# Four of every 32 gathered columns picked by TensorE and VectorE; experts' pieces spread; bias as three bf16 rows; tail in two parts

## The edit

The gather keeps 28 of 32 columns of a chunk. For the other four the whole node table (20 numbers x 49 blocks per lane) is held in SBUF as three bf16 parts. A matmul with a ones matrix spreads each edge's lane number, VectorE turns it into a one-hot, six bf16 matmuls of 490 columns (two halves of the fields, three parts) bring all 49 blocks' numbers of that lane into PSUM, and VectorE multiplies by a mask of the block and reduces into the ring. This runs three chunks ahead (LEAD), and the first three before the first chunk. The experts' pieces are spread over 30 chunks, one or two behind each. The bias becomes one bf16 matmul over 65 partitions that hold three rows. The second layer's four outputs share two PSUM banks in place of four. ScalarE copies the scores of the next chunk after the pieces rather than before. The tail runs in two halves of the blocks, and the carry row's scatter is issued ahead of the fetch of the ends.

```diff
+    PICKED = 4
+    LEAD = 3
...
+        SPREAD = NCH - 2
...
         def y_slot(t):
-            return p_y[t][:, 0:D]
+            return p_y[t // 2][:, t % 2 * D:(t % 2 + 1) * D]
+
+        def with_t(g, t):
+            return min(t | 1, tiles(g) - 1)
...
         def pieces_after(k):
-            lo = AHEAD + 2 * k if k >= 0 else 0
-            return range(min(lo, len(PIECES) + 1), min(AHEAD + 2 * k + 2 if k >= 0 else AHEAD, len(PIECES) + 1))
+            rest = len(PIECES) + 1 - AHEAD
+            if k < 0:
+                return range(AHEAD)
+            return range(AHEAD + min(rest, rest * k // SPREAD), AHEAD + min(rest, rest * (k + 1) // SPREAD))
...
# GpSimd
-                for c in range(KC):
+                for c in range(KC - PICKED):
                     pool.indirect_dma_start(rec[:, k % RING, c, :], None, node_dram,
...
# VectorE
+            def spread_row(q):
+                at = slice(q * PICKED, (q + 1) * PICKED)
+                shape = [P, PICKED, P]
+                s.did(dve.tensor_tensor(spread_lane, ident[:].unsqueeze(1).broadcast_to(shape),
+                                        lane_of[:, at].unsqueeze(2).broadcast_to(shape), ALU.mult))
+                s.did(dve.tensor_tensor(on_block, lane[:, 0:B].unsqueeze(1).broadcast_to([P, PICKED, B]),
+                                        block_of[:, at].unsqueeze(2).broadcast_to([P, PICKED, B]), ALU.is_equal))
...
+            def lanes_of(q):
+                dve.wait_ge(picked, PER * q + 1)
+                s.step(dve.tensor_scalar(on_lane, p_t[1][:, 0:PICKED * P], node_at[:, 0:1], None, ALU.is_equal))
+                on_by.append(s.n)
+
+            def column(q, j):
+                dve.wait_ge(picked, PER * q + 2 + j)
+                s.step(dve.tensor_tensor(found, out_halves.rearrange("p h (f b) -> p h f b", b=B),
+                                         on_block[:, j].unsqueeze(1).unsqueeze(1).broadcast_to([P, 2, FIELDS, B]), ALU.mult))
+                found_by.append(s.n)
+                s.step(dve.tensor_reduce(rec[:, q % RING, KC - PICKED + j, :].rearrange("p (h f) -> p h f", h=2), found,
+                                         AX.X, ALU.add))
...
             normalize(0)
+            fill_tables()
+            split_bias()
+            spread_row(0)
+            for q in range(LEAD):
+                lanes_of(q)
+                for j in range(PICKED):
+                    column(q, j)
+                spread_row(q + 1)
...
             for k in range(NCH):
...
-                for n in pieces_after(k):
+                ns = list(pieces_after(k))
+                if ns:
+                    expert(ns[0])
+                if picked_in(k):
+                    lanes_of(k + LEAD)
+                for n in ns[1:]:
+                    if picked_in(k):
+                        for i in range(PICKED // 2):
+                            column(k + LEAD, i)
                     expert(n)
+                if picked_in(k):
+                    for i in range(PICKED // 2 if len(ns) > 1 else 0, PICKED):
+                        column(k + LEAD, i)
+                    if picked_in(k + 1):
+                        spread_row(k + LEAD + 1)
...
# TensorE
+            def column(q, j):
+                pe.wait_ge(m_step, on_by[q])
+                if found_at(q, j):
+                    pe.wait_ge(m_step, found_by[found_at(q, j) - 1])
+                for h in range(2):
+                    for n, t in enumerate(tables):
+                        mm = nc.tensor.matmul(out_halves[:, h, :], on_lane[:, j * P:(j + 1) * P], t[:, h, :],
+                                              start=(n == 0), stop=(n == 2))
+                mm.then_inc(picked, 1)
...
-                    nc.tensor.matmul(y_slot(t), ones[0:1, :], b2r[0:1, e, :], start=False, stop=True).then_inc(f_y, 1)
+                    nc.tensor.matmul(y_slot(t), ones_b[0:THIRD, :], b2_parts[0:THIRD, e, :], start=False, stop=True).then_inc(f_y, 1)
...
+            for k in range(NCH):
+                ns = list(pieces_after(k))
+                if ns:
+                    first_half(ns[0])
+                    second_half(ns[0])
+                if picked_in(k):
+                    row(k + LEAD)
+                for n in ns[1:]:
+                    first_half(n)
+                    if picked_in(k):
+                        for j in range(PICKED // 2):
+                            column(k + LEAD, j)
+                    second_half(n)
+                if picked_in(k):
+                    for j in range(PICKED // 2 if len(ns) > 1 else 0, PICKED):
+                        column(k + LEAD, j)
...
# ScalarE
             for k in range(NCH):
-                if k + 1 < NCH:
-                    scores(k + 1)
                 weights(k)
                 lines(k)
                 for n in pieces_after(k):
                     expert(n)
+                if k + 1 < NCH:
+                    scores(k + 1)
```

More of the change, by code:

```diff
@@ L1261, in gps_kernel @@
     adst = part(HEADS * (SLOTS + 1)).rearrange("p (h c) -> p h c", h=HEADS)
+    FIELDS = RW // 2
+    found = part(2 * FIELDS * B).rearrange("p (h f b) -> p h f b", h=2, f=FIELDS)
+    spread_lane = part(PICKED * P // 2).bitcast(BF16).rearrange("p (j m) -> p j m", j=PICKED)
+    on_block = part(PICKED * B).rearrange("p (j b) -> p j b", j=PICKED)
+    ones_b = part(P // 2).bitcast(BF16)
+    table_low = part(FIELDS * B).bitcast(BF16).rearrange("p (h n) -> p h n", h=2)
+    on_lane = kvks[:, 2 * P:2 * P + PICKED * P // 2].bitcast(BF16)
+    lane_of, block_of = before[:], down[:]
+    assert PICKED * NCH <= P
     part = carve(big[:, SLOT_AT:BIG_SIZE], BIG_SIZE - SLOT_AT)
@@ L1337, in _ @@
                 sp.dma_start(W2[:, e], fW2[e].rearrange("(f p) n -> p f n", p=P)).then_inc(f_ld, 16)
-            sp.dma_start(b2r[0:1], fb2.rearrange("(o e) d -> o e d", o=1)).then_inc(f_ld, 16)
+            for n in range(3):
+                sp.dma_start(b2_raw[32 * n:32 * n + 1], fb2.rearrange("(o e) d -> o e d", o=1)).then_inc(f_ld, 16)
             sp.wait_ge(x_out, 16 * (2 + 2 * NG))
@@ L1554, in gps_kernel @@
         adst0 = sb4("adst0", [P, HEADS])
-        ends4 = sb4("t_ends", [P, 4, NV])
-        crow = sb4("t_crow", [P, FW])
-        rowc = sb4("rowc", [P, 3, HE])
+        ends4 = corner[:, 0:4 * NV].rearrange("p (n v) -> p n v", n=4)
+        crow = corner[:, 4 * NV:4 * NV + FW]
+        rowc = up[:, 0:3 * HE].rearrange("p (n w) -> p n w", n=3)
+        table_high = sb4("table_high", [P, 2, 2, FIELDS * B], BF16)
+        tables = (table_high[:, 0], table_high[:, 1], table_low)
         p_t = [c4.enter_context(nc.psum_tensor(f"f_t{j}", [P, 512], F32)) for j in range(2)]
         p_h = [c4.enter_context(nc.psum_tensor(f"f_h{j}", [P, 512], F32)) for j in range(2)]
-        p_y = [c4.enter_context(nc.psum_tensor(f"f_y{j}", [P, 512], F32)) for j in range(TG)]
+        p_y = [c4.enter_context(nc.psum_tensor(f"f_y{j}", [P, 512], F32)) for j in range(TG // 2)]
+        p_out = c4.enter_context(nc.psum_tensor("p_out", [P, 1024], F32))
+        out_halves = p_out[:].rearrange("p (h w) -> p h w", h=2)[:, :, 0:FIELDS * B]
         p_c, p_d = p_t
@@ L1569, in gps_kernel @@
         m_out = [sem4("m_out0"), sem4("m_out1")]
-        t_ends, t_turned, t_arg, t_exp, t_sum, t_back, t_row, t_put, t_carry, t_reach = (
-            sem4(n) for n in ("t_ends_ready", "t_turned", "t_arg_ready", "t_exp_ready", "t_sum_ready", "t_back", "t_row",
-                              "t_put", "t_carry_in", "t_reach_in"))
+        t_ends, t_turned, t_sum, t_back, t_row, t_put, t_carry = (
+            sem4(n) for n in ("t_ends_ready", "t_turned", "t_sum_ready", "t_back", "t_row", "t_put", "t_carry_in"))
+        t_reach = [sem4("t_reach0_in"), sem4("t_reach1_in")]
         s_ld, s_a, s_b = sem4("s_ld"), sem4("s_a"), sem4("s_b")
@@ L1583, in gps_kernel @@
         AHEAD = 4
+        SPREAD = NCH - 2
         HALF = N_SLOT // 2
+        TAIL = (0, B // 2, B)
+        assert TAIL[1] % 2 == 0
         def tiles(g):
@@ L1601, in pieces_after, with picked_in @@
         def pieces_after(k):
-            lo = AHEAD + 2 * k if k >= 0 else 0
-            return range(min(lo, len(PIECES) + 1), min(AHEAD + 2 * k + 2 if k >= 0 else AHEAD, len(PIECES) + 1))
-        assert AHEAD + 2 * NCH >= len(PIECES) + 1
+            rest = len(PIECES) + 1 - AHEAD
+            if k < 0:
+                return range(AHEAD)
+            return range(AHEAD + min(rest, rest * k // SPREAD), AHEAD + min(rest, rest * (k + 1) // SPREAD))
+        def picked_in(k):
+            return k + LEAD < NCH
+        spread_by, on_by, found_by, rec_by, bias_by = [], [], [], [], []
+        picked = sem4("picked_columns")
+        PER = 1 + PICKED
         block = c4.enter_context(nc.Block())
@@ L1674, in _ @@
                                     bounds_check=NP - 1, oob_is_err=False).then_inc(t_put, 16)
[L1676 to L1707, removed]
```

(239 more changed lines are left out.)

154 lines of the change are left out of this document (93 added, 61 removed).

## The program it belongs to

```python
h = (x_flat @ W_gat).reshape(M, HEADS, NUM_EXPERTS)
a_src = (h * att_src).sum(-1)
a_dst = (h * att_dst).sum(-1)
e = jax.nn.leaky_relu(a_src[src] + a_dst[dst], negative_slope=0.2)
e_max = jax.ops.segment_max(e, dst, num_segments=M)
ee = jnp.exp(e - e_max[dst])
denom = jax.ops.segment_sum(ee, dst, num_segments=M)
alpha = ee / (denom[dst] + 1e-16)
agg = jax.ops.segment_sum(h[src] * alpha[:, :, None], dst, num_segments=M).reshape(M, 16) + b_gat
scores = _layernorm(agg, ln_gamma, ln_beta).reshape(M, HEADS, NUM_EXPERTS).mean(1)
topk_s, topk_i = jax.lax.top_k(scores, TOP_K)
w = jax.nn.softmax(topk_s, axis=-1)
for ei in range(NUM_EXPERTS):
    g = jnp.where(topk_i == ei, w, 0.0).sum(-1)
    hh = jax.nn.gelu(x @ W1[ei] + b1[ei], approximate=False)
    out = out + g[..., None] * (hh @ W2[ei] + b2[ei])
```

## The kernel as it stood

| what | before |
|---|---|
| time, median of 3 runs | 3055.07 us (3053.84 to 3055.72) |
| profiled execution: its time, its span | 3054.56 us, 3052.8 us |
| first and last indirect DMA of the edge stream (L1664, 1024 of them) | 1553.8 and 2865.3 us |
| TensorE busy in 1700 to 2000 us, granted clock | 248.83 of 300 us, 0.93 |
| GpSimd busy in 1700 to 2000 us | 228.06 of 300 us |
| last store of the stream's results ends | 2883.3 us (2880.52 + 2.73) |
| fetch of the segments' ends (L1670), 49 indirect DMAs | 46.3 us busy, 32.3 us idle before them |
| adding the expert outputs (L1992) on the chain | from 2989.64 us, 57.50 us |

### Its profile

One profiled execution on the slowest core, in us unless ns is written; L12 is line 12 of the kernel. 1 busy time (PEld: TensorE's weight loads), 2 busy tenths in 40 slices (PEclk: granted clock), 3 DMA queues, 4 the chain that ended last, 5 costly groups with the idle time before them and its releaser, 6 DMA issues.

```text
span 3052.8 us, 26594 instructions
## 1 busy us (share of the span) xinstructions
PE 1957.8 (64%) x6744; PEld 1272.2 (42%) x6744; DVE 1470.8 (48%) x3955; ACT 1008.5 (33%) x2402; POOL 2024.2 (66%) x2096
## 2 busy tenths in 40 slices
PE   1753888888877777775466778878877887700000
PEld 0542555555555555555433445444544544400000
DVE  8997666666667777666402222122122212211229
ACT  8862333343343434623312222222223232300100
POOL 0004777777777777777767777777777777777540
PEclk9765999999978888886577999999999999855555
DMA  3023333333334444444311121211212111211326
GB/s 111 1 61 95 103 104 103 104 104 103 104 107 115 117 113 123 120 118 105 76 35 32 33 39 33 35 33 34 40 33 40 34 33 32 43 25 18 97 47 228
DMA packets 185961, 223.68 MB, mean 73 GB/s; under 512 B 66558, under 2 KB 149719, under 8 KB 185682
## 3 DMA queue, kind: packets, MB, share of 16 engines
q0 software_dynamic: 80000, 130.79, 20.0%
q1 hardware_dynamic: 105810, 91.19, 9.6%
HBM read 172.67 MB, written 49.17 MB: 73 GB/s over the span
## 4 chain that ended last, share of the span: by engine, by line
PE 25%; POOL 10%; DVE 7%; issue 4%; ACT 3%; DMA 1%; DVEq 0%; POOLq 0%; ACTq 0%
PE f_y L1706 11%; PE f_h L1693 10%; POOL big L1664 8%; PE f_y L1708 4%; DVE res L1992 2%; POOL big L1670 1%; DVE m_stream L1870 1%; DVE m_stream L1865 1%; ACT m_stream L1747 1%; ACT L1763 0%; ACT pair L1757 0%; DVE lists L1847 0%; ACT big L1763 0%; ACT m_stream L1740 0%; DVE lists L1862 0%
## 5 line engine op out<-in xcount | busy, mean ns | idle before, releaser
L1664 POOL DMA_INDIRECT big<-node_dram,src x1024 | 992.9, 970 | 319.8 <-issue 311.4
L888 POOL DMA_INDIRECT g_rows<-y_dram,lists x880 | 856.3, 973 | 279.1 <-issue 251.1
L901 PE MATMUL g_sum<-g_rows,g_hot 128*128 128x257 f32 x1760 | 534.5, 456 | 249.4 <-DMA g_rows<-y_dram,lists 248.8
L1022 DVE TENSOR_TENSOR big<-big,g_sum 128x257 f32 x880 | 371.5, 422 | 347.2 <-PE g_sum L901 260.4
L1693 PE MATMUL f_h<-pair,big 128*128 128x512 f32 (+1 forms) x832 | 400.4, 637 | 209.2 <-ACT pair L1757 121.9
L901 PEld LDWEIGHTS g_sum<-g_rows,g_hot 128*128 128x128 f32 x1760 | 371.7, 222 | 378.3 <-DMA g_rows<-y_dram,lists 303.2
L1706 PE MATMUL f_y<-big 128*128 128x256 f32 x1568 | 388.4, 389 | 0.7 <-DVE big L1820 0.7
L1820 DVE TENSOR_TENSOR big<-f_y,big 128x256 f32<-128x256 f32 x147 | 62.6, 426 | 630.9 <-PE f_y L1708 527.3
L1693 PEld LDWEIGHTS f_h<-pair,big 128*128 128x128 f32 x832 | 168.2, 215 | 417.4 <-issue 195.2
L1706 PEld LDWEIGHTS f_y<-big 128*128 128x128 f32 x1568 | 286.0, 190 | 104.0 <-issue 71.3
L1763 ACT ACTIVATE big<-f_h,b1c 128x512 f32<-128x512 f32 (+1 forms) x208 | 136.9, 664 | 474.7 <-PE f_h L1693 474.3
(11 more groups left out here) (318 smaller groups left out, 2480.3 us busy)
## 6 DMA issues: line engine op xcount, KB each, us to landing
big<-delta_dram SPq DMA_DIRECT2D x49, 384.0 KB, 4.3
delta_dram<-big SPq DMA_DIRECT2D x36, 512.0 KB, 3.0
big<-node_dram,src POOLq DMA_INDIRECT x1024, 2.4
g_rows<-y_dram,lists POOLq DMA_INDIRECT x880, 2.8
value_dram<-m_stream SPq DMA_DIRECT2D x32, 384.0 KB, 2.3
y_dram<-big SPq DMA_DIRECT2D x6, 1028.0 KB, 6.6
big<-in_x_dram SPq DMA_DIRECT2D x6, 1024.0 KB, 10.1
big<-in_x_dram SPq DMA_DIRECT2D x48, 128.0 KB
```

What stands on the lines that cost most here:

```text
L888: pool.indirect_dma_start(rowsg[:, t % G, :], None, y_dram, bass.IndirectOffsetOnAxis(ap=idx1[:, t:t + 1], axis=0)).then_inc(gath[n % STEP ...
L901: nc.tensor.matmul(p_sum[j][:, 0:YW], hot[:, t % G, :], rowsg[:, t % G, :], start=True, stop=True).then_inc(g_mm, 1)
L1022: dve.tensor_tensor(a, a, p_sum[j][:, 0:YW], ALU.add).then_inc(g_sum, 1)
L1664: pool.indirect_dma_start(rec[:, k % RING, c, :], None, node_dram, bass.IndirectOffsetOnAxis(ap=src2[:, k * KC + c:k * KC + c + 1], axis=0 ...
```

## Timing with the edit

The kernel now needs 5.5% more time.

| what | before | after |
|---|---|---|
| time, median | 3054.9 us (3053.84 to 3055.72) | 3222.74 us (3219.59 to 3228.9) |
| ratio, 95% interval | | 1.0552 [1.0534, 1.057] |
| profiled execution: its time, its span | 3054.56 us, 3052.8 us | 3222.24 us, 3220.2 us |
| first multiply of a chunk's values, last one | 1642.2, 2875.7 us | 1690.6, 3059.8 us |
| last store of the stream's results has landed | 2883.3 us | 3064.9 us (3056.17 + 8.76) |

The kernel became 167.4 us slower in the profiled span: 181.6 us later at the end of the stream, 14.2 us given back by the tail.

What follows compares the result with a forecast made beforehand. The prediction took the in-order loop of pieces, columns and scans to become the bound: first chunk near 1690 us plus 1370 us of chunks, stream end near 3075, tail 170 less some 12; stated 3215 us, between 3095 and 3300.

Steps and rivals of the forecast that it cites:

- GpSimd's gathers bound the stage before: Edge stream before the change: 1024 gathers at 1.281 us, 41.0 us a chunk; removing 128 saves GpSimd 164 us.
- the experts' loop was the near second: Experts' loop before: 44.4 us a chunk with two pieces, behind only 24 chunks, absorbed by the ring.
- the first pair of columns: Picked columns in a chunk with two pieces: first pair adds 4 us, second with spreading 7 us before the scans.
- a column takes 1.35 us on TensorE: Each picked column: six bf16 matmuls 1.35 us, VectorE's multiply and reduction 1.18 us each, about 2.8 us together.
- 0.5 us of the bias: Experts' second layer: of the bias's 0.62 us a tile about 0.5 goes, 4 us in two pieces.
- chunks take 51.5 us with two pieces and 39.5 with one: Loop after the change: 19 chunks with two pieces, 11 with one, 1410 us, less about 40 for the last group.
- the first chunk comes near 1690 us: Ahead of the stream: three chunks' columns, the tables and four pieces put the first chunk near 1690 us.
- the stream ends near 3075: End of the edge stream after the change: near 3075 us, 190 us later than before.
- the tail gains some 12 us: Tail after the stream, 170 us before: gains some 12 us by its halves and the early carry.
- The strongest way to the other side: Edge stream: columns and scans hide behind pieces, GpSimd keeps bounding, ends near 2890 us; faster by over 0.2% given 0.2.

## Afterwards

### Why the prediction was right

The main cause of the loss is the picked columns' work, in series in the loop of experts and scans that TensorE, VectorE and ScalarE run in program order. With the columns left out altogether and 28 gathers kept the kernel took 2869.17 us; with all 32 gathered and no columns 3034.17 us; with the columns 3222.74 us. So four columns of each chunk cost 353.6 us on TensorE and VectorE to save 165.0 us on GpSimd, and the rest of the change gained 21.6 us (3055.79 - 3034.17, the kernel before as run beside it). The three make up the loss by the way they are formed (353.6 - 165.0 - 21.6 is 167.0 us; 3222.74 - 3054.9 is 167.8). Of the 353.6 us some 52 lie ahead of the first chunk, whose value multiply came at 1690.6 us with the columns and at 1638.1 without. The spread of the pieces is a smaller cause: with the columns, but two pieces behind each chunk as before, the kernel took 3184.01 us.

- That GpSimd's gathers bound the stage before, at 1.281 us each, and that 128 fewer are worth 164 us: right. The two runs without columns differ by 165.0 us.
- That the experts' loop was the near second and would take over: right. Before, GpSimd waited 8.4 us in all for a place in the ring; after, it waited 320.9 us for VectorE in the stream, while no engine was busy throughout.
- That the first pair of columns adds 4 us and the second, with the spreading, 7 us ahead of the scans: right. The chain of waits shows 4.1 and 7.5 us, and TensorE's pause about the scans grew from 10.7 to 17.5 us.
- That a column takes 1.35 us on TensorE and returns after 2.8 us: right at the full clock. There the matmuls took 1.25 us of the chain and the return was 2.83 us; at the lower clock, below, it was 4.04. With two of the six matmuls the kernel took 96.1 us less; with VectorE's two passes replaced by one small copy 180.9 us less. So both lie on the path; the two runs do not take away like shares, and part of the 180.9 us is the clock.
- That 0.5 us of the bias would go in each tile: right for the bias, 0.62 to 0.11 us. The eight matmuls of a tile's second layer became 0.19 us shorter as well, which was not counted: a tile went from 2.55 to 1.85 us.
- That chunks take 51.5 us with two pieces and 39.5 with one, and 30 of them 1370 us with the small last group: close. From one chunk's value multiply to the next it was 50.9 us on average with two (17 chunks) and 41.1 with one (10 chunks), the last group's chunks left out.
- That the first chunk comes near 1690 us and the stream ends near 3075, 190 us later: the first multiply came at 1690.6 us, 48.4 us later than before, and the last store landed at 3064.9, 181.6 us later. For the first chunk no sum was given, so that so close a hit is in part luck.
- That the tail gains some 12 us: 14.2 us; how its parts share in that was not run.
- The total: an end of the stream at 3075 us and a tail of 170 - 12 us add up to 3233 us, and the stated 3215 us lies 18 below that, for no reason given. The measured 3222.74 us lies between the two.
- The strongest way to the other side was that columns and scans hide behind the pieces, 2890 us. They did not: 353.6 us for 128 columns is 2.76 us each, near a column's whole return of 2.83.

The forecast did not count the clock. Of the 79 returns of a column under 5 us, 26 took 4.04 us and not 2.83, an estimated 31 us in all (26 times 1.21). The granted clock was 0.50 or began to fall in these, and most are in rows of four columns that follow each other, where TensorE idled 1.43 us ahead of each column while VectorE multiplied. With the small copy in place of VectorE's two passes the same rows kept a clock of 1.00 (1581 to 1608 us) and a return of 1.83 us. The granted clock in 1700 to 2000 us went from 0.93 to 0.86. In order of time, TensorE after a busy stretch and after a pause of the changed kernel:

```profile
2008.14 3.60 PE L2038 MATMUL f_h<-pair,big 128*128 128x512 f32 x8
...
2021.76 6.50 PE L2038 MATMUL f_h<-pair,big 128*128 128x512 f32 x8 [10.02 <-ACT big L2139]
```

The same eight instructions take 3.60 us at the level of 2.4 GHz (granted clock 1.00 in 2008.14 to 2011.70 us) and 6.50 us after 10.02 us of idleness, when most of them run at 1.2 GHz (0.50 in 2021.76 to 2026.50 us). The section "What this means for kernel authors" of "Trainium Architecture — The Big Picture" in the Trainium skill says that "PE runs at 1.2 or 2.4 GHz depending on recent activity", and this trace agrees. Before the change the hidden layer after the scans took 5.88 us of the chain, so such restarts were slow there too. Without the columns and with 28 gathers the clock in 1700 to 2000 us was 0.88, little above the 0.86 with them, in a kernel 353.6 us faster. So the clock is a small part of the loss as far as the traces tell; no run holds it fixed.

### What to carry to other kernels

Work moved off the busiest engine is not priced by its busy time on the others but by the loop in which it lands: here a column's 1.25 us of matmuls and 2.35 us of VectorE's passes came, but for what one reduction overlaps with the next matmuls, in series with what stands behind them in three in-order programs. Add up the second-longest loop before relieving the first. Here the loop's 44.4 us a chunk behind 24 of 32 chunks, an estimated 1066 us, stood beside GpSimd's 1311.5 us (1553.8 to 2865.3), and the difference was smaller than the 353.6 us that were moved in, all the more with 165.0 us taken off GpSimd. When two engines hand a single PSUM buffer to and fro, count the round trip (2.83 us), not the longer of the two, and look at the clock in it (4.04 us where it was 0.50).

### What the runs showed of the hardware

An indirect DMA issue on GpSimd, 0.94 us as a rule, once took 25.42 us in the tail. In order of time, after the change:

```profile
3127.32 28.59 DVE L1992 SCALAR_TENSOR_TENSOR res<-big,gate,res 128x256 f32<-128x256 f32 x72
3128.49 0.94 POOL L1708 DMA_INDIRECT big<-value_dram,end_i  x1 [0.30 <-issue]
3129.73 1.26 POOL L1708 DMA_INDIRECT big<-value_dram,end_i  x1 [0.30 <-issue]
3129.81 27.02 SPq L1672 DMA_DIRECT2D big<-delta_dram  x24
3131.30 25.42 POOL L1708 DMA_INDIRECT big<-value_dram,end_i  x1 [0.30 <-issue]
3157.03 0.94 POOL L1708 DMA_INDIRECT big<-value_dram,end_i  x1 [0.31 <-issue]
```

It began four microseconds into VectorE's 72 back-to-back additions with two inputs in SBUF and ended 0.8 us after them; the five other kernels with this tail show one of 25 to 27 us as well. Before, when the same fetch was over before the additions began, the longest was 0.947 us. The section "Who interferes with whom" of the page "SBUF — State Buffer" in the Trainium skill says that a VectorE instruction with two SBUF inputs contends with a GpSimd instruction that reads SBUF, as its second input comes through a read interface that the two share. That would fit, but the same section infers that the generation of a DMA's descriptors needs the write interface, by which the additions would not stall it. 24 transfers of SyncE ran in the same 27 us as well. Such transfers without the additions did not do it: in 3072 to 3092 us they moved 334 GB/s and no issue took over 0.97 us, against 306 GB/s in 3129 to 3158 us. The additions without transfers were not run. The long issue cost the tail little: VectorE waited 5.2 us for the last rows after its additions.
